# The first expert product takes its bias from a column of ones, and VectorE makes the low part of relu from the bank

### What does this kernel compute?

```python
x = x + attn(layernorm(x))                      # 8 heads, inner width 64, q and k normalised, causal
h = layernorm(x)
normed = h * rsqrt(mean(h * h) + 1e-8) * norm_weight
shared = relu(normed @ sw1 + sb1) @ sw2 + sb2   # 128 -> 512 -> 128
probs = sigmoid(normed @ router_w.T)
scores, idx = top_k(probs, 2)
w = scores / (sum(scores) + 1e-6)
routed = sum over the 2 of  w * (relu(normed @ ew1[e] + eb1[e]) @ ew2[e] + eb2[e])
x = x + shared + routed
```

### Which lines change?

The last column of z, column 127, is set to one and no longer computed. A layer-normalised row sums to zero, so that value is minus the sum of the others: the weights' rows 0 to 126 become differences to row 127 (both with their norm weights), and row 127 of the weights becomes the bias. The router's weights get the same differences, and the bias columns of the packed first weights go away. For that, each expert's raw load gets three transfers more (row 127 of w1 broadcast to partitions 0 to 126, in two parts, and the bias, element by element, into partition 127), and its split one pass more on ScalarE and one on VectorE. In a unit ScalarE makes one relu per chunk, without bias, and VectorE makes the low part as max(bank, 0) minus high. So a bank is free for the next up after VectorE's pass.

```diff
+        nw_last, rw_last = sb("nw_last", [P, 1]), sb("rw_last", [P, E])
+        w1_last = [sb(f"w1_last{u}", [P, HC, P]) for u in range(2)]
-        hf = sb("hf", [P, HC, BLK])
...
-                     (wqkv_sb[:, :], w_qkv), (wout_sb[:, :], w_out), (rwT_sb[:, :], router_w)]
+                     (wqkv_sb[:, :], w_qkv), (wout_sb[:, :], w_out), (rwT_sb[:, :], router_w),
+                     (nw_last[:, :], norm_w[D - 1:D].partition_broadcast(P)), (rw_last[:, :], router_w[D - 1, :].partition_broadcast(P))]
...
                 sp.dma_start(packed(n, u)[1][:, HC * D:], b2.partition_broadcast(P)).then_inc(raw_in[u], 16)
+                for lo, hi in ((0, 112), (112, D - 1)):
+                    sp.dma_start(w1_last[u][lo:hi, :, :], w1[D - 1, :, 1:H1].partition_broadcast(hi - lo)).then_inc(raw_in[u], 16)
+                sp.dma_start(w1_last[u][D - 1:D, :, :], w1[:, :, 0].rearrange("p c -> c p").unsqueeze(0)).then_inc(raw_in[u], 16)
...
-                    wait_apart(sp, h_done, (j + 1) * HC)
+                    wait_apart(sp, up_psum, (j + 1) * HC)
...
             def up(j, w1, rows):
                 for c in range(HC):
-                    wait(pe, h_done, (j - 1) * HC + (c + 1))
+                    wait(pe, h_low_done, (j - 1) * HC + (c + 1))
...
             def split_high(n, u, part):
-                    nc.scalar.activation(high_low(w1, HC * P, 0).rearrange("p (c h) -> p c h", c=HC), w1_raw[u][:, :, 1:H1], ACT.Copy, scale=nw_s[:, :]).then_inc(w_high_done, 1)
+                    nc.scalar.activation(w1_last[u][:, :, :], w1_last[u][:, :, :], ACT.Copy, scale=last_s[:, :]).then_inc(w_last_done, 1)
+                    nc.scalar.activation(high_low(w2, HC * D, 0).rearrange("p (c h) -> p c h", c=HC), w2_raw[u][:, :, :], ACT.Copy, scale=WS).then_inc(w_high_done, 1)
                 else:
-                    nc.scalar.activation(high_low(w2, HC * D, 0).rearrange("p (c h) -> p c h", c=HC), w2_raw[u][:, :, :], ACT.Copy, scale=WS).then_inc(w_high_done, 1)
+                    act.wait_ge(w_folded, n + 1)
+                    nc.scalar.copy(high_low(w1, HC * P, 0).rearrange("p (c h) -> p c h", c=HC), w1_last[u][:, :, :]).then_inc(w_high_done, 1)
...
             def hidden(j, u):
                 wait(act, down_psum, j - 1)
                 for c in range(HC):
                     act.wait_ge(up_psum, j * HC + (c + 1))
-                    wait(act, h_low_done, (j - 1) * HC + (c + 1))
-                    nc.scalar.activation(hf[:, c, :], bank[c][:, :], ACT.Relu, bias=bias)
-                    nc.scalar.activation(hT[u][:, 0, c, :], bank[c][:, :], ACT.Relu, bias=bias).then_inc(h_done, 1)
+                    nc.scalar.activation(hT[u][:, 0, c, :], bank[c][:, :], ACT.Relu).then_inc(h_done, 1)
...
+            nc.gpsimd.memset(zf[:, :, D - 1:D], 1.0)
...
-                centre(s, zf, mv_f, rstd_f, z_done)
+                centre(s, zf, mv_f, rstd_f, z_done, D - 1)
...
             def split_low(n, u, part):
                 if part == 0:
+                    dve.wait_ge(w_last_done, n + 1)
+                    nc.vector.scalar_tensor_tensor(w1_last[u][:, :, :], w1_raw[u][:, :, 1:H1], nw_s[:, 0:1], w1_last[u][:, :, :], ALU.mult, ALU.subtract).then_inc(w_folded, 1)
+                    dve.wait_ge(w_high_done, n * 2 + 1)
+                    nc.vector.scalar_tensor_tensor(high_low(w2, HC * D, 1).rearrange("p (c h) -> p c h", c=HC), w2_raw[u][:, :, :], WS,
+                                                   high_low(w2, HC * D, 0).rearrange("p (c h) -> p c h", c=HC), ALU.mult, ALU.subtract)
                 else:
+                    dve.wait_ge(w_high_done, n * 2 + 2)
+                    nc.vector.tensor_tensor(high_low(w1, HC * P, 1).rearrange("p (c h) -> p c h", c=HC), w1_last[u][:, :, :],
+                                            high_low(w1, HC * P, 0).rearrange("p (c h) -> p c h", c=HC), ALU.subtract).then_inc(w_split_done, 1)
...
                     dve.wait_ge(h_done, j * HC + (c + 1))
-                    nc.vector.tensor_tensor(hT[u][:, 1, c, :], hf[:, c, :], hT[u][:, 0, c, :], ALU.subtract).then_inc(h_low_done, 1)
+                    nc.vector.scalar_tensor_tensor(hT[u][:, 1, c, :], bank[c][:, :], 0.0, hT[u][:, 0, c, :], ALU.max, ALU.subtract).then_inc(h_low_done, 1)
```

More of the change, by code:

```diff
@@ L47, in preln_attention_moe @@
     ROW = D + 2
-    W1_ROW = HC * P + HC
+    W1_ROW = HC * P
     W2_ROW = HC * D + D
@@ L72, in preln_attention_moe @@
         rw_s, rw16 = sb("rw_s", [P, E]), sb("rw16", [P, 2, E], fp16)
-        nw_s = sb("nw_s", [P, 1])
+        nw_last, rw_last = sb("nw_last", [P, 1]), sb("rw_last", [P, E])
+        not_last, nw_own, nw_end, nw_s, last_s = (sb(n, [P, 1]) for n in ("not_last", "nw_own", "nw_end", "nw_s", "last_s"))
+        w1_last = [sb(f"w1_last{u}", [P, HC, P]) for u in range(2)]
         w1_raw = [sb(f"w1_raw{u}", [P, HC, H1]) for u in range(2)]
@@ L161, in preln_attention_moe @@
         raw_in, w1_kept, w2_kept = ([sem(f"{n}{u}") for u in range(2)] for n in ("raw_in", "w1_kept", "w2_kept"))
-        w_high_done, w_split_done = sems("w_high_done w_split_done")
+        w_last_done, w_folded, w_high_done, w_split_done = sems("w_last_done w_folded w_high_done w_split_done")
         bn_a_done, mv_a_done, ln_a_done, rstd_a_done, xc_done = sems("bn_a_done mv_a_done ln_a_done rstd_a_done xc_done")
@@ L277, in preln_attention_moe @@
         CONSTS = 2
-        SMALL = 16 * 6
+        SMALL = 16 * 8
+        RAW = 16 * 6
         UNITS = NB + SLOTS
@@ L671, in split_high @@
                 if part == 0:
-                    act.wait_ge(raw_in[u], (n // 2 + 1) * 48 if isinstance(n, int) else n * 24 + (48 - 24 * u))
+                    act.wait_ge(raw_in[u], (n // 2 + 1) * RAW if isinstance(n, int) else n * (RAW // 2) + (RAW - RAW // 2 * u))
                     if not isinstance(n, int) or n >= 3:
@@ L785, in _, with hidden @@
             rounds(act, body, split)
-            def hidden(j, u, w1):
+            def hidden(j, u):
                 wait(act, down_psum, j - 1)
                 for c in range(HC):
-                    bias = w1[:, HC * P + c:HC * P + c + 1]
                     act.wait_ge(up_psum, j * HC + (c + 1))
-                    wait(act, h_low_done, (j - 1) * HC + (c + 1))
-                    nc.scalar.activation(hf[:, c, :], bank[c][:, :], ACT.Relu, bias=bias)
-                    nc.scalar.activation(hT[u][:, 0, c, :], bank[c][:, :], ACT.Relu, bias=bias).then_inc(h_done, 1)
-            with_splits(act, lambda b, u: hidden(b, u, sw1_sb), split_high)
+                    nc.scalar.activation(hT[u][:, 0, c, :], bank[c][:, :], ACT.Relu).then_inc(h_done, 1)
+            with_splits(act, lambda b, u: hidden(b, u), split_high)
             with act.Fori(0, SLOTS - 2, 2) as r:
                 for u in range(2):
-                    hidden(r + (u + NB), u, w1_in[u])
-            hidden(SLOTS - 1 + NB, 0, w1_in[0])
+                    hidden(r + (u + NB), u)
+            hidden(SLOTS - 1 + NB, 0)
             def times_gate(b, v):
@@ L898, in statistics_f, with centre @@
                 statistics(s, x_all, bn_f, bn_f_done)
-            def centre(s, dst, mv, rstd, done):
+            def centre(s, dst, mv, rstd, done, width):
                 for t in range(TPS):
-                    ins = nc.vector.tensor_scalar(dst[:, t, :], seq_tile(x_all, s, t).rearrange("p a d -> p (a d)"), mv[:, t, 0:1], rstd[:, t:t + 1],
+                    ins = nc.vector.tensor_scalar(dst[:, t, 0:width], seq_tile(x_all, s, t).rearrange("p a d -> p (a d)")[:, 0:width], mv[:, t, 0:1], rstd[:, t:t + 1],
                                                   ALU.subtract, ALU.mult)
@@ L908, in centre_a @@
                 wait(dve, xT_psum, s)
-                centre(s, xc, mv_a, rstd_a, xc_done)
+                centre(s, xc, mv_a, rstd_a, xc_done, D)
             def centre_f(s):
                 dve.wait_ge(rstd_f_done, s + 1)
-                centre(s, zf, mv_f, rstd_f, z_done)
+                centre(s, zf, mv_f, rstd_f, z_done, D - 1)
             def qk_lengths(s):
@@ L967, in split_low @@
                 w1, w2 = packed(n, u)
-                dve.wait_ge(w_high_done, n * 2 + (part + 1))
                 if part == 0:
-                    nc.vector.scalar_tensor_tensor(high_low(w1, HC * P, 1).rearrange("p (c h) -> p c h", c=HC), w1_raw[u][:, :, 1:H1], nw_s[:, 0:1],
-                                                   high_low(w1, HC * P, 0).rearrange("p (c h) -> p c h", c=HC), ALU.mult, ALU.subtract)
-                    nc.vector.tensor_scalar(w1[:, HC * P:W1_ROW], w1_raw[u][:, :, 0], WS, None, ALU.mult)
-                else:
-                    nc.vector.scalar_tensor_tensor(high_low(w2, HC * D, 1).rearrange("p (c h) -> p c h", c=HC), w2_raw[u][:, :, :], WS,
-                                                   high_low(w2, HC * D, 0).rearrange("p (c h) -> p c h", c=HC), ALU.mult, ALU.subtract).then_inc(w_split_done, 1)
+                    dve.wait_ge(w_last_done, n + 1)
```

(22 more changed lines are left out.)

### What did one profiled run look like?

One profiled execution on the slowest core, in us unless ns is written; L12 is line 12 of the kernel. 1 busy time (PEld: TensorE's weight loads), 2 busy tenths in 40 slices (PEclk: granted clock), 3 DMA queues, 4 the chain that ended last, 5 costly groups with the idle time before them and its releaser, 6 DMA issues.

```text
span 725.6 us, 22504 instructions
## 1 busy us (share of the span) xinstructions
PE 584.3 (81%) x6621; PEld 404.0 (56%) x6621; DVE 555.1 (77%) x2095; ACT 543.0 (75%) x1291; POOL 280.9 (39%) x317
## 2 busy tenths in 40 slices
PE   1798888888887888887599997999999999999000
PEld 0455555555555545554377775777777777777000
DVE  3578887888887888887788885888888878887276
ACT  3688777777886778785599995887888888886154
POOL 2013343334432443344400000566666666676300
PEclk9999999999999999999699999999999999999555
DMA  5101111111111111111662324576776677674598
GB/s 141 48 28 56 54 60 53 43 51 58 58 51 36 58 58 51 41 48 46 170 140 99 129 78 127 163 195 193 195 197 198 196 196 194 191 201 127 145 326 253
DMA packets 91345, 86.20 MB, mean 119 GB/s; under 512 B 9649, under 2 KB 72433, under 8 KB 91313
## 3 DMA queue, kind: packets, MB, share of 16 engines
q1 hardware_dynamic: 82224, 67.05, 33.7%
q0 software_dynamic: 9088, 18.76, 7.5%
HBM read 51.51 MB, written 30.07 MB: 112 GB/s over the span
## 4 chain that ended last, share of the span: by engine, by line
PE 51%; DVE 18%; issue 10%; ACT 9%; SPq 4%; DMA 4%; POOL 2%; DVEq 1%; ACTq 0%; POOLq 0%
PE bank L600 19%; PE bank L591 18%; PE bank L435 3%; ACT probs L653 3%; PE bank L479 3%; PE bank L448 3%; PE bank L581 2%; DVE qk L937 2%; SPq L400 2%; ACT nT L740 2%; DVE bn_f L883 2%; DVE topi L998 2%; DVE qkn L927 1%; DMA got<-out_rows 1%; PE bank L480 1%
## 5 line engine op out<-in xcount | busy, mean ns | idle before, releaser
L871 POOL DMA_INDIRECT out_rows<-y,dest x156 | 152.2, 976 | 168.7 <-DVE y L1133 129.6
L856 POOL DMA_INDIRECT sent_rows<-z,row_u x128 | 124.2, 970 | 229.3 <-DVE row_u L1034 199.7
L1128 DVE TENSOR_TENSOR hT<-hf,hT 128x512 f16<-128x512 f32 x220 | 150.8, 691 | 52.4 <-ACT hT L794 44.8
L793 ACT ACTIVATE hf<-bank,w_in 128x512 f32<-128x512 f32 x156 | 109.4, 701 | 44.4 <-PE bank L591 43.4
L653 ACT ACTIVATE probs<-bank 128x384 f32<-128x384 f32 x256 | 110.9, 489 | 1.3 <-PE bank L466 1.3
L600 PE MATMUL bank<-w_in,hT 128*128 128x128 f16 x1872 | 110.9, 219 | 1.0 <-issue 1.0
L591 PE MATMUL bank<-xsT,w_in 128*128 128x512 f16 x468 | 109.1, 383 | 1.1 <-DVE xsT L1144 1.1
L794 ACT ACTIVATE hT<-bank,w_in 128x512 f16<-128x512 f32 x156 | 110.0, 705 | 0.0
L600 PEld LDWEIGHTS bank<-w_in,hT 128*128 128x128 f16 x1872 | 106.2, 98 | 1.4 <-issue 1.2
L591 PEld LDWEIGHTS bank<-xsT,w_in 128*128 128x128 f16 x468 | 44.5, 99 | 48.6 <-issue 2.2
L479 PE MATMUL bank<-probs,vx 128*32 128x256 f32 x512 | 62.2, 399 | 0.0
(11 more groups left out here) (150 smaller groups left out, 1092.8 us busy)
## 6 DMA issues: line engine op xcount, KB each, us to landing
w_in<-w_parts SPq DMA_DIRECT2D x39, 320.0 KB
xs<-sent_rows SPq DMA_DIRECT2D x39, 260.0 KB
w_in<-w_parts SPq DMA_DIRECT2D x39, 258.0 KB
got<-out_rows SPq DMA_DIRECT2D x32, 256.0 KB, 4.5
x_all<-in_L_attn_x_dram SPq DMA_DIRECT2D x32, 128.0 KB
nT_all<-nT SPq DMA_DIRECT2D x32, 128.0 KB
out_dram<-x_all SPq DMA_DIRECT2D x16, 256.0 KB, 4.3
w_parts<-w_in SPq DMA_DIRECT2D x8, 320.0 KB, 2.6
```

Of the source, the lines that this page charges most:

```text
L793: nc.scalar.activation(hf[:, c, :], bank[c][:, :], ACT.Relu, bias=bias)
L856: nc.gpsimd.indirect_dma_start(out=sent_rows, out_offset=bass.IndirectOffsetOnAxis(ap=row_u[u][:, t, k:k + 1], axis=0), in_=z[u][:, t, :], ...
L871: nc.gpsimd.indirect_dma_start(out=out_rows, out_offset=bass.IndirectOffsetOnAxis(ap=dest[u][:, t:t + 1], axis=0), in_=y[u][:, t, :], in_o ...
L1128: nc.vector.tensor_tensor(hT[u][:, 1, c, :], hf[:, c, :], hT[u][:, 0, c, :], ALU.subtract).then_inc(h_low_done, 1)
```

### How fast was the old version?

| what | value |
|---|---|
| median of 3 runs | 727.76 us (723.4 to 729.79) |
| the profiled execution | 727.46 us |
| its span in the trace | 725.6 us, mean granted clock 0.946 |
| TensorE busy | 584.3 us (81%) |
| VectorE busy | 555.1 us (77%) |
| ScalarE busy | 543.0 us (75%) |

### What was expected?

TensorE was taken to pace the expert stretch, with the added cost mostly in the start, which ScalarE's first split holds up. 2.2 + 2.1 + 2.3 + 2 + 2 - 1 = 9.6 us on 727.76 gave 737 us, range 728 to 758.

### What happened to the run time?

The edit hardly moved the run time (+0.42%).

| what | before | after |
|---|---|---|
| median, 20 runs each | 726.93 us | 730.26 us |
| ratio after / before | | 1.0042, 95% interval 1.0023 to 1.0061 |
| the profiled execution | 727.46 us | 728.39 us |
| its span | 725.6 us | 726.6 us |
| ScalarE busy | 543.0 us | 418.8 us |

The change costs about 3.1 us (the ratio's 0.42% of 726.93; the two medians lie 3.3 us apart). ScalarE was relieved of 124 us of work, and the kernel became slower. The profiled execution of after lies 1.9 us under the median of its runs, so its span shows less of the loss than the medians do.

What follows compares the result with a forecast made beforehand.

Steps and rivals of the forecast that it cites:

- ScalarE's second relu pass is off the path in the expert stretch: Expert stretch: dropping one of ScalarE's two relu passes per chunk shortens nothing, TensorE being busy 220.73 of 225 us.
- The bank that now waits for VectorE brings no new wait: Expert units: banks come free after VectorE's subtraction, still before the next unit's first product, so no new wait on TensorE.
- The end gives back 1 us: End of the kernel: the 1.03 us TensorE idles ahead of the last down product is gained, minus 1 us.
- Five more issues and a slow landing make the first split 4.3 us late: Start, ahead of ScalarE's first split: five issues of 0.43 us add 2.2 us, the 512-element load's landing about 2.1 us.
- Three longer splits, 2.3 us, and late loads behind them, 2 us: Start: one more VectorE pass in each of three early splits, 2.3 us; second and third splits' loads arriving late, 2 us.
- The late loads: Start: an allowance of 2 us for the second and third splits' loads arriving late.
- The shared stretch pays 2 us for its splits: Shared stretch: six issues and a slow landing fill 9.4 us, VectorE has one more pass per split; 2 us allowed.
- the sum's allowances for trouble: Start and shared stretch: estimated additions for slow landing 2.1 us, late loads 2 us, and the shared stretch 2 us.
- the slow landing: Start: the load of 512 four-byte elements lands in 7 us, about 2.1 us over the broadcast's 4.9.
- issues and passes: Start: five more load issues, 2.2 us, and one more VectorE pass in each of three early splits, 2.3 us.
- The rival named beforehand: Start: element load lands within the small one's 2.1 us, only issues and passes remain, about 730 us; within 1% 0.36.

### Why the prediction had the right side and too large a size

The main cause of the outcome: the change makes the start of the attention pipeline 5.5 us longer (VectorE's first copy of the transposed q and k comes at 29.50 us instead of 23.98), and only part of that is won back. Of the 5.5 us, 3.10 are the first split's longer wait for its loads, 2.12 the longer chains of the three early splits, 0.30 the second split's wait. (A split makes the high and low parts of one expert's weights; the fold is the column of ones with all that it brings, the relu part is ScalarE's single pass and VectorE's low part from the bank.) The kernel went from 726.93 to 730.26 us, a ratio of 1.0042 (1.0023 to 1.0061); 737 us had been forecast from a sum of +9.6 us. With the fold alone the kernel took 732.99 us (ratio 1.0086), of which about 2.1 us arise at its end, by slower stores of GpSimd that the changed kernel does not have; with the relu part alone it took 725.56 us (ratio 0.9963).

- *ScalarE's second relu pass is off the path in the expert stretch.* Right. ScalarE's busy time fell from 181.62 to 90.74 us in those 225 us, TensorE's stayed (220.73 and 221.23), and the last up was exactly as late as the first routed up, 3.78 us.
- *The bank that now waits for VectorE brings no new wait.* Nearly right: with the relu part alone TensorE waited 0.77 us for it, once, at the second shared unit (0.40 us in the changed kernel), and the wait for the first routed rows, 3.12 us before and 2.40 with the relu part alone, took it in.
- *The end gives back 1 us, the time for which TensorE idles ahead of the last down product.* The size came near, the path was another. What releases the gathering is GpSimd's last store of expert outputs, and GpSimd had last waited for VectorE's output of the last slot but one. That output came 1.40 us sooner with the relu part alone (666.73 us against 668.13), since VectorE no longer waits for ScalarE's second pass ahead of it, and the first gather 1.39 us sooner. In the changed kernel 1.43 us were won back there. The relu part alone measured 2.7 us over the whole kernel by its ratio (interval 0.16% to 0.59%), 1.7 us by its median.
- *Five more issues and a slow landing make the first split 4.3 us late.* Too large: 3.10 us, 13.51 against 10.41. The issues were right: the load that ended the wait was issued at 7.88 us instead of 5.40, 2.48 us later, where 2.2 had been taken. The landing was too large: from that issue to the split 5.63 us passed instead of 5.01, 0.62 us more, where 2.1 had been taken. The bias load of 512 four-byte elements was rightly suspected, all the same. With the same 2 KB in four contiguous runs the split started at 11.79 us and the ratio was 1.0012, so the small elements cost 1.3 to 1.7 us. The Trainium skill (DMA: Bandwidth & Descriptors, "Specifications") gives 512 bytes as the smallest transfer at line rate; the trace agrees in direction, with those 1.72 us between 4-byte and 512-byte pieces.
- *Three longer splits, 2.3 us, and late loads behind them, 2 us.* The passes were right: each longer chain adds 0.70 to 0.72 us in the trace, 2.12 us in all. The late loads were far too large: only the second split waited for its loads, and that added 0.30 us. With the early splits in their old two passes and all loads kept, the first copy of q and k was 3.87 us late instead of 5.52. Only 1.65 us were won, because the second split then waited 0.93 us for its loads.
- *The shared stretch pays 2 us for its splits.* Wrong: from the end of the attention to the first routed up the lateness went from 3.66 to 3.78 us. The loads came in time: the last one of a split was issued at 385.92 us, and the split began at 392.05 us without a wait. VectorE still had room (busy 68.51 of 78 us), and TensorE set the pace (77.61 of 78 us). That ScalarE had been relieved (74.76 us busy before, 46.19 after) is not the reason: with the fold alone ScalarE was busy for 70.84 of the 78 us, and the lateness went from 3.39 to 3.21 us.
- *What the sum had no term for.* Over the attention the changed kernel won back 1.86 us. About 1.3 us of it is the loop, which takes 20.07 us for two sequences instead of 20.18, and 0.34 us come at once between the fifth and the sixth copy of q and k. Both belong to the fold: all five kernels that have it show them, the three without it do not.

So the step that failed is the sum's allowances for trouble. The late loads were put at 2 us and measured 0.30, the shared stretch at 2 us and measured 0.12, the slow landing at 2.1 us and measured 0.62; and what the attention would win back was put at nothing and measured 1.86 us. The start came out 5.5 us longer instead of 8.6. The two terms of the start that were read from rows of the trace as they stand, issues and passes, came out (2.48 us for 2.2, 2.12 us for 2.3). The rival named beforehand, a bias load that costs nothing, would have given 730 us too, but it is not what happened, so that its time was met is luck.

One idea of ours about the cause fell as well: that the splits cost only because they stand ahead of the attention. Moved three rounds later, they left the kernel before at a ratio of 1.0, although its first copy of q and k came 7.5 us sooner, and made the changed one slower, 1.0076. There the changed kernel was 2.68 us late at the first copy by its two small loads and the router's longer chain alone, and 2.87 us more by the fifth, in a stretch in which TensorE's mean granted clock was 0.80 against 0.95. How much of that is the clock stays open.

Two more things stay open. For the last 1.35 us that the profiled execution won back between the first gather and its end no run was made: that stage waits for DMA, and the lateness moved between 3.3 and 0.9 us within it. And the 1.4 us of the first split's delay that contiguous runs did not take away were not divided between the issues and the broadcast.

### What carries over to other kernels?

Work taken from an engine that waits for another is worth only what it frees at the ends of the pipeline: 124 us less on ScalarE brought 1.4 us in the trace here. Weigh a preparation step ahead of a pipeline by its loads first, and the many-element ones above all: the same 2 KB cost 1.3 to 1.7 us more as four-byte pieces than as 512-byte runs. A term that was read from rows of the trace came out here, an allowance for trouble did not: before adding one, look whether the instruction concerned waits at all, and how much room it has. And delays that stand side by side do not add: taking the longer passes away won 1.65 us and not 2.12, since a wait for loads came to light behind them.

### What did the runs show of the hardware?

TensorE's granted clock falls for a short time in the middle of the attention, at places and in numbers that differ between the kernels. The stretches of ten us ahead of such a fall and with it, in the changed kernel (stretch and length; busy us and instructions of TensorE, its weight loads, VectorE, ScalarE and GpSimd; mean granted clock; DMA's busy share and GB/s):

```profile
130.00:140.00 10.00, 8.49 (x104) 5.41 (x97) 8.31 (x48) 8.01 (x26) 3.95 (x5) 1.00 0.17 55
140.00:150.00 10.00, 7.92 (x70) 5.09 (x66) 6.91 (x32) 6.05 (x20) 2.90 (x3) 0.83 0.13 43
```

A mean of 0.83 is part of the ten us at 1.2 GHz and the rest at 2.4. In the ten us ahead TensorE was busy for 8.49 us, with 104 products, at full clock. Each such fall cost about 1.6 us (two sequences of the changed kernel took 21.66 us instead of 20.07), and the eight traces have one to four of them in the attention's loop. The kernels before and after have two each, so their traces can be compared; the kernel with the bias in contiguous runs has four and the one with short early splits three, so only their starts are. One fall is half of what this change costs.

The loop's 0.10 us per two sequences came at one place. VectorE before:

```profile
185.70 0.31 DVE L889 BATCH_NORM_AGGREGATE mv_a<-bn_a 128x2 f32<-128x6 f32 x2
186.00 0.24 DVE L994 MAX8 top<-pr 128x8 f32<-128x8 f32 x2
```

and after:

```profile
190.07 0.25 DVE L895 BATCH_NORM_AGGREGATE mv_a<-bn_a 128x2 f32<-128x6 f32 x2
190.27 0.24 DVE L1002 MAX8 top<-pr 128x8 f32<-128x8 f32 x2
```

The same two instructions start 0.30 us apart before and 0.20 us after, with no wait shown. The five kernels with the fold have the shorter loop, the three without do not; the cause was not tried.
